# An attention block followed by a channel filter: the order of the work on every engine made anew

### Which function is being tuned?

```python
theta = einsum('bchw,kc->bkhw', x, theta_w)            # 32 channels, transposed to b, n, k
phi   = _pool2(einsum('bchw,kc->bkhw', x, phi_w))      # 32 channels, 256 pooled pixels
beta  = softmax(einsum('bnk,bkm->bnm', theta, phi), axis=-1)
g     = _pool2(einsum('bchw,kc->bkhw', x, g_w))        # 128 channels, 256 pooled pixels
o_in  = einsum('bcm,bnm->bcn', g, beta)
o     = einsum('bchw,kc->bkhw', o_in, o_w)
a     = gamma * o + x
out   = a + einsum('fc,bchw->bfhw', toeplitz1d_circular(taps, 256), a)
```

### What was edited?

No product is added or dropped. On every engine the work of an image is put in a new order, and the PSUM banks are dealt out anew. TensorE interleaves the two transposed score products with the g and theta products of the next image, splits the attention product into one with the high and one with the low probabilities, sets some low products apart from the high ones, and makes the shift product ahead of the next theta product and of the transposes of g. ScalarE now rounds x (GpSimd did) and copies theta's high part (a DMA did), and takes the high probabilities ahead of the full ones; VectorE takes over one output copy; each image is stored during the following one.

```diff
-        def thetaphi_bank(par, h):
-            return turn_ps[par] if h == 0 else tp_o_in_ps
-
-        def g_bank(par, h):
-            return g_out_ps if h == 0 else turn_ps[par]
-
-        def gT_bank(i, par):
-            bank = turn_ps[0] if is_first(i, par) else turn_ps[1 - par]
-            return bank[:, 0:M]
+        def thetaphi_bank(i, par, h):
+            return turn_ps[0] if is_first(i, par) and h == 1 else tp_g_o_in_ps
+
+        def g_bank(i, par, h):
+            if h == 0:
+                return g_out_ps
+            return turn_ps[1] if is_first(i, par) else tp_g_o_in_ps
+
+        def gT_bank(par):
+            return turn_ps[par][:, 0:M]
 
         def o_in_bank(i, par, h):
-            return scores_ps[h][:, 0, :] if is_last(i, par) else tp_o_in_ps
+            if is_last(i, par):
+                return scores_ps[h][:, 0, :]
+            return turn_ps[1 - par] if h == 0 else tp_g_o_in_ps
 
         def out_bank(i, par, h, f):
-            if f == 0:
-                return turn_ps[par if h == 0 else 1 - par]
-            return tp_o_in_ps if h == 1 and is_last(i, par) else g_out_ps
+            if h == 0:
+                return turn_ps[par] if f == 0 else g_out_ps
+            if f == 1:
+                return turn_ps[1 - par]
+            return tp_g_o_in_ps if is_last(i, par) else g_out_ps
...
-            def copy_theta_high(i, par, h):
-                sp.wait_ge(theta_hi_ready, upto(2, i, par, h + 1))
-                cols = slice(h * HALF, (h + 1) * HALF)
-                sp.dma_start(theta_aug[K:2 * K, par, cols].bitcast(F32),
-                             theta_aug[0:K, par, cols].bitcast(F32)).then_inc(theta_copied[h], 16)
...
+            def store(i, par):
+                for h in range(2):
+                    for f in range(CT):
+                        sp.wait_ge(out_evacuated[h][f], upto(1, i, par, 1))
+                sp.dma_start(out_v[2 * i + par], y[:, par]).then_inc(y_stored[par], 16)
+
             def image(i, par):
-                if has_next(i, par):
-                    for h in range(2):
-                        copy_theta_high(*following(i, par), h)
                 if has_next_but_one(i, par):
-
                     for h in range(2):
                         sp.wait_ge(x_lo_ready[h], upto(1, i, par, 1))
                     load(i + 1, par)
+                if not is_first(i, par):
+                    store(*preceding(i, par))
                 if has_next(i, par):
                     x_edges(*following(i, par))
-
-                    sp.wait_ge(out_evacuated[1][1], upto(1, i, par, 1))
-                    sp.dma_start(out_v[2 * i + par], y[:, par]).then_inc(y_stored[par], 16)
...
-            def x_high(i, par, h):
-                cols = slice(h * HALF, (h + 1) * HALF)
-                pool.wait_ge(x_loaded[h][par], 16 * (i + par))
-                pool.wait_ge(x_used, upto(2, i, par, h - 3))
-                pool.sem_inc(x_buffer_free, 1)
-                nc.gpsimd.tensor_copy(x_hi[:, par, :, cols], x_raw[:, par, :, cols]).then_inc(x_hi_ready[h], 1)
...
             def image(i, par):
                 if has_next(i, par):
-                    prob_low(i, par, 0)
-                    pool.wait_ge(theta_lo_ready, upto(2, *following(i, par), 2))
-                    prob_low(i, par, 1)
+                    for h in range(2):
+                        pool.wait_ge(theta_lo_ready, upto(2, *following(i, par), h + 1))
+                        prob_low(i, par, h)
                 if has_next_but_one(i, par):
                     for h in range(2):
-                        x_high(i + 1, par, h)
                         x_low(i + 1, par, h)
...
                 act.wait_ge(x_loaded[h][par], 16 * (i + par))
+                if not is_second(i, par):
+                    act.wait_ge(x_used[h], upto(2, i, par, -2))
                 nc.scalar.copy(x_hi[:, par, :, cols], x_raw[:, par, :, cols]).then_inc(x_hi_ready[h], 1)
...
+            def theta_copy(i, par, h):
+
+                nc.scalar.copy(theta_aug[K:2 * K, par, h * HALF:(h + 1) * HALF], thetaphi[0:K, h, :]).then_inc(theta_copied, 1)
...
             def probabilities(i, par, h):
+                nc.scalar.activation(prob[:, h], scores_ps[h][:, :, :], ACT.Exp).then_inc(prob_ready, 1)
+
+            def probabilities_high(i, par, h):
+
                 act.wait_ge(scoresT_done, upto(2, i, par, h + 1))
-                nc.scalar.activation(prob[:, h], scores_ps[h][:, :, :], ACT.Exp).then_inc(prob_ready, 1)
-
-            def probabilities_high(i, par, h):
-
                 nc.scalar.activation(prob_hi[:, h], scores_ps[h][:, :, :], ACT.Exp).then_inc(prob_hi_ready, 1)
...
             def image(i, par):
                 ni, npar = following(i, par)
-                ahead = has_next(i, par)
-                if ahead and not is_first(i, par):
-                    take_thetaphi_rest(ni, npar, 0)
+                gT_high(i, par)
+                probabilities_high(i, par, 0)
+                if has_next(i, par):
+                    theta_high(ni, npar, 0)
                 probabilities(i, par, 0)
-                probabilities_high(i, par, 0)
-                if ahead:
+                if has_next(i, par):
                     take_thetaphi_rest(ni, npar, 1)
-                    for h in range(2):
-                        theta_high(ni, npar, h)
+                probabilities_high(i, par, 1)
+                if has_next(i, par):
+                    theta_high(ni, npar, 1)
                 probabilities(i, par, 1)
-                probabilities_high(i, par, 1)
+                if not has_next(i, par):
+                    for h in range(2):
+                        o_in_high(i, par, h)
+                    for h in range(2):
+                        out_of_psum(i, par, h, 1)
+                    return
+                for h in range(2):
+                    theta_copy(ni, npar, h)
+                if has_next_but_one(i, par):
+                    x_high(i + 1, par, 0)
                 o_in_high(i, par, 0)
-                if ahead:
-                    exp_sums(ni, npar, 0)
-                else:
-                    o_in_high(i, par, 1)
-                out_of_psum(i, par, 0, 0)
-                if ahead:
-                    exp_sums(ni, npar, 1)
-                    ln_sums(ni, npar)
-                    gT_high(ni, npar)
-                out_of_psum(i, par, 1, 0)
-                out_of_psum(i, par, 1, 1)
+                for h in range(2):
+                    exp_sums(ni, npar, h)
+                ln_sums(ni, npar)
+                if has_next_but_one(i, par):
+                    x_high(i + 1, par, 1)
+                for f in (1, 0):
+                    out_of_psum(i, par, 1, f)
+                if has_next_but_one(i, par):
+                    take_thetaphi_rest(i + 1, par, 0)
...
-            gT_low(0, 0)
-            sum_thetaphi(0, 1, 0)
 
             def image(i, par):
                 ni, npar = following(i, par)
                 if not has_next(i, par):
+                    gT_low(i, par)
                     for h in range(2):
                         prob_low(i, par, h)
                     for h in range(2):
                         o_in_low(i, par, h)
-                    out_of_psum(i, par)
+                    for h in range(2):
+                        out_of_psum(i, par, h, 0)
                     return
+                if is_first(i, par):
+                    gT_low(i, par)
+                sum_thetaphi(ni, npar, 0)
+                pool_phi(ni, npar, 0)
                 if not is_first(i, par):
-                    sum_thetaphi(ni, npar, 0)
-                pool_phi(ni, npar, 0)
+                    gT_low(i, par)
+                theta_low(ni, npar, 0)
+                pool_g(ni, npar, 0)
                 sum_thetaphi(ni, npar, 1)
                 pool_phi(ni, npar, 1)
-                pool_g(ni, npar, 0)
-                theta_low(ni, npar, 0)
                 split_phi(ni, npar)
                 theta_low(ni, npar, 1)
+                pool_g(ni, npar, 1)
                 maxima(ni, npar, 0)
                 o_in_low(i, par, 0)
                 maxima(ni, npar, 1)
-                pool_g(ni, npar, 1)
-                out_of_psum(i, par)
+                out_of_psum(i, par, 0, 1)
                 o_in_high(i, par, 1)
                 o_in_low(i, par, 1)
                 shifts(ni, npar)
-                gT_low(ni, npar)
+                out_of_psum(i, par, 0, 0)
                 for h in range(2):
                     shift_rows(ni, npar, h)
...
+            def attention_input_high(i, par, h):
+
+                if h == 0 and is_first(i, par):
+                    pe.wait_ge(g_pooled, 2)
+                elif h == 0 and has_next(i, par):
+                    pe.wait_ge(out_evacuated[0][0], upto(1, i, par, 0))
                 elif has_next(i, par):
-                    pe.wait_ge(o_in_lo_ready[0], upto(1, i, par, 1))
-                bank = o_in_bank(i, par, h)
```

(141 more changed lines are left out.)

48 lines of the change are left out of this document (19 added, 29 removed).

### What did one profiled run look like?

One profiled execution on the slowest core, in us unless ns is written; L12 is line 12 of the kernel. 1 busy time (PEld: TensorE's weight loads), 2 busy tenths in 40 slices (PEclk: granted clock), 3 DMA queues, 4 the chain that ended last, 5 costly groups with the idle time before them and its releaser, 6 DMA issues.

```text
span 290.8 us, 4366 instructions
## 1 busy us (share of the span) xinstructions
PE 279.3 (96%) x1214; PEld 212.5 (73%) x1214; DVE 221.9 (76%) x388; ACT 208.3 (72%) x492; POOL 178.7 (61%) x100
## 2 busy tenths in 40 slices
PE   7698899999999999999999999999999999999985
PEld 4486677777777777777777777777777777777773
DVE  7967859778785977879697777859777795977752
ACT  3797676786967677697767769676776977677663
POOL 7055766848676684867668486766848676684200
PEclk9969999999999999999999999999999999999999
DMA  6640946467484636648463564846366484746233
GB/s 215 184 70 11 225 161 183 76 203 187 154 218 163 199 68 206 180 156 222 160 194 70 203 178 162 222 154 194 82 203 167 162 221 156 194 87 172 48 146 144
DMA packets 18137, 46.53 MB, mean 160 GB/s; under 512 B 2753, under 2 KB 3343, under 8 KB 16880
## 3 DMA queue, kind: packets, MB, share of 16 engines
q1 hardware_dynamic: 17772, 46.10, 55.8%
q10 hardware_dynamic: 276, 0.20, 0.2%
q0 software_dynamic: 80, 0.13, 0.1%
HBM read 17.37 MB, written 16.78 MB: 117 GB/s over the span
## 4 chain that ended last, share of the span: by engine, by line
PE 91%; DVE 4%; DMA 1%; ACT 1%; issue 1%; ACTq 0%; DVEq 0%
PE psY L821 9%; PE psV L718 5%; PE psV L832 5%; PE psY L832 5%; PE psY L693 5%; PE psY L694 5%; PE psY L695 5%; PE psV L694 5%; PE psV L693 5%; PE psV L695 5%; PE psY L825 5%; PE psY L718 4%; PE psX L758 4%; PE psV L837 3%; PE psZ L758 3%; PE psZ L772 3%
## 5 line engine op out<-in xcount | busy, mean ns | idle before, releaser
L358 POOL TENSOR_TENSOR prob_lo<-prob,prob_hi 128x1024 fp32r<-128x1024 f32 x30 | 71.9, 2395 | 63.8 <-DVE theta_aug L538 41.6
L345 POOL TENSOR_TENSOR x_lo<-x_raw,x_hi 128x1024 fp32r<-128x1024 f32 x30 | 72.1, 2403 | 13.3 <-DVE theta_aug L538 8.1
L417 ACT ACTIVATE psX<-psX,neg_max 128x256 f32<-128x256 f32 x64 | 28.5, 445 | 33.1 <-DVE neg_max L587 33.1
L446 ACT COPY y<-psV 128x512 f32<-128x512 f32 x32 | 18.9, 592 | 26.6 <-PE psV L837 26.5
L353 POOL CAST x_hi<-x_raw 128x1024 fp32r<-128x1024 f32 x28 | 29.1, 1038 | 13.7 <-PE psY L805 12.6
L605 DVE TENSOR_TENSOR theta_aug<-psZ,own_tile 16x512 fp32r<-16x512 f32 x32 | 20.5, 678 | 20.6 <-PE psZ L765 20.6
L417 ACT ACTIVATE psZ<-psZ,neg_max 128x256 f32<-128x256 f32 x64 | 29.5, 479 | 0.0
L532 DVE TENSOR_TENSOR thetaphi<-psY,thetaphi_rest 64x512 f32<-64x512 f32 x16 | 10.9, 683 | 17.7 <-ACT thetaphi_rest L397 17.6
L821 PE MATMUL psY<-prob_hi,gT_hi 128*128 128x512 f32 x60 | 23.6, 394 | 0.0
L821 PE MATMUL psY<-prob_hi,gT_lo 128*128 128x512 f32 x60 | 23.5, 391 | 0.0
L538 DVE TENSOR_TENSOR theta_aug<-thetaphi,theta_aug 32x512 fp32r<-32x512 f32 x32 | 21.8, 683 | 1.0
(11 more groups left out here) (150 smaller groups left out, 762.7 us busy)
## 6 DMA issues: line engine op xcount, KB each, us to landing
x_raw<-x SPq DMA_DIRECT2D x30, 512.0 KB, 5.2
out<-y SPq DMA_DIRECT2D x15, 1024.0 KB, 4.0
x_edge<-x_hi SPq DMA_DIRECT2D x64, 104.0 KB
x_edge<-x_lo SPq DMA_DIRECT2D x32, 104.0 KB
theta_aug<-theta_aug SPq DMA_DIRECT2D x30, 64.0 KB, 2.0
x_raw<-x SPq DMA_DIRECT2D x4, 256.0 KB, 4.0
out<-y SPq DMA_DIRECT2D x4, 256.0 KB, 2.1
band_rev<-ring SPq DMA_DIRECT2D x2, 128.0 KB, 4.0
```

Source lines behind the costliest of these rows:

```text
L345: nc.gpsimd.tensor_tensor(x_lo[:, par, :, cols], x_raw[:, par, :, cols], x_hi[:, par, :, cols].bitcast(F32), ALU.subtract).then_inc(x_lo_r ...
L358: nc.gpsimd.tensor_tensor(prob_lo[:, h], prob[:, h], prob_hi[:, h].bitcast(F32), ALU.subtract).then_inc(prob_lo_ready, 1)
L417: last = nc.scalar.activation(tiles[:, t, :], tiles[:, t, :], ACT.Exp, bias=neg_max[:, col:col + 1], accum_out=exp_sum[:, col:col + 1])
```

### How long did it take before?

| | |
|---|---|
| time, median of 3 runs (range) | 291.59 us (291.59 to 293.25) |
| the profiled execution: its own time, its span | 292.89 us, 290.8 us |
| granted TensorE clock, mean, as a share of full speed | 0.987 |
| busy share of the span: TensorE, VectorE, ScalarE, GpSimd | 96%, 76%, 72%, 61% |
| the chain that ended last, share by engine | PE 91%, DVE 4%, DMA 1%, ACT 1%, issue 1% |
| one image, 137.12 to 154.10 us (start of the same filter product) | 16.98 us |
| two transposes; shift product (start to the start of the next) | 0.14 us; 0.06 us |
| ScalarE: high part of theta, x32, mean; copy of an output tile, x32, mean | 617 ns; 592 ns |

### What happened to the run time?

Change in run time: -3.5%.

The changed kernel took 282.07 us (281.79 to 282.32, four runs), the kernel before 292.16 us (291.59 to 293.25, four runs): a ratio of 0.965, 95% interval 0.9615 to 0.9685. The profiled execution took 282.32 us, its span is 280.3 us.

What follows compares the result with a forecast made beforehand. TensorE, busy 96% of the span, bounds the kernel; of at most 0.7 us open an image 0.45 is won, 6.7 us over 15 images, taking 291.6 to about 285. Predicted 285.0 us, range 281.5 to 290.0.

Steps and rivals of the forecast that it cites:

- at most 0.7 us an image: TensorE's breaks between matmuls: an image recurs after 16.94 us against 16.2 of products, about 11 us open over 15 images.
- the floor of 16.2 us an image: TensorE's products of one image unbroken: 14.7 us wide matmuls, 1.1 score products, 0.3 transposes and shift product.
- 0.45 of the 0.7 us are won: TensorE's breaks in each image: 0.45 us taken as won, times 15 is 6.7 us, 291.6 to about 285.
- The waits that it named: TensorE late by 0.12 and 0.25 us at scores, 0.15 at the first low attention product, short waits for shift rows.
- The inputs arrive early because VectorE does half of theta and g ahead: VectorE's order: phi directly follows the second theta sum; most of TensorE's late inputs then arrive 0.3 to 1 us early.
- ScalarE's load rises to about 247 us and its slack will do: ScalarE gains x and theta copies, loses output copies: 208 us become about 247, 87% of the time; slack 2 us an image.
- The way to the other side: ScalarE delivers theta or row sums late, TensorE waits 0.5 us more in each image: 299 us; chance of slower 0.09.

Runs made afterwards that it cites:

- one, two and three of them: Kernel before with g's first-half pooling later on VectorE: 292.87 us; also low attention products behind both high ones: 288.16; also transposed scores parted: 290.12.

### Why was the prediction right in kind and short in size?

The main cause: in the kernel before, TensorE lost 0.72 us in each image in short breaks at late inputs, and the new orders took them away. The kernel went from 292.16 to 282.07 us. 14 images at 16.20 instead of 16.92 us are 10.1 us; the first image gave 1.2 us more, and the last one took 2.0 of it back.

Read from start to start in two neighbouring images of the kernel before (141.61 to 175.42 us), the products lost 0.41 and 0.40 us at the scores (which need phi and theta's low part), 0.20 and 0.19 at the transposed scores (which need the shift rows), and 0.25 and 0.09 at the low attention products: 0.77 on average. The changed kernel loses nothing at the first and the last of these, and 0.04 us more than before where the transposes now stand right ahead of a transposed score product. That makes 0.72.

The rows of the kernel before (start, duration, what was done, and in brackets idle time and what ended it): a weight load of TensorE that waits for a shift row, VectorE's second sum of theta and phi, and its last step for phi.

```profile
142.17 0.30 PEld L772 LDWEIGHTS psZ<-theta_aug,phi_aug 112*128 112x128 f32 x2 [0.30 <-DVE theta_aug L605]
145.00 0.68 DVE L532 TENSOR_TENSOR thetaphi<-psY,thetaphi_rest 64x512 f32<-64x512 f32 x1 [1.18 <-ACT thetaphi_rest L397]
148.37 0.41 DVE L550 TENSOR_TENSOR phi_aug<-phi_pool,phi_aug 32x256 fp32r<-32x256 f32 x1
```

The changed kernel, the same two steps of VectorE and the low part of the attention:

```profile
138.93 0.68 DVE L538 TENSOR_TENSOR thetaphi<-psY,thetaphi_rest 64x512 f32<-64x512 f32 x1
141.36 0.42 DVE L556 TENSOR_TENSOR phi_aug<-phi_pool,phi_aug 32x256 fp32r<-32x256 f32 x1
144.31 0.69 DVE L574 TENSOR_TENSOR o_in_lo<-psV,o_in_hi 128x512 fp32r<-128x512 f32 x1
```

In the kernel before phi was complete at 148.78 us, the moment at which an unbroken run would have started the scores, and too late for their weights, which an unbroken run loads 0.23 us ahead; the scores started at 149.03, 0.24 us after phi (0.10 in the next image; what the other 0.14 us went to, the profile does not show). In the changed kernel it was complete at 141.78, 0.71 us ahead of the scores.

That it is the order and not who rounds x or copies theta was shown by giving the rounding back to GpSimd and the theta copies back to the DMA queue in the changed kernel: 281.99 us, against 282.07. That the eight narrow score products are not slow because they stand in a row was shown by putting them side by side again in the changed kernel: 282.55 us, 0.96 us for the eight. Single moves were not enough: the kernel before with one, two and three of them took 292.87, 288.16 and 290.12 us, against 291.8 to 292.5 without. How much the new order of each engine gives by itself is not shown.

- "TensorE bounds the kernel, only the small breaks can be won, at most 0.7 us an image": right, and the floor of 16.2 us an image, worked out from product counts and paces, was reached (16.20). That the two agree so closely is in part luck. The forecast had 14.7 us for 64 wide products, 1.1 for eight scores and 0.3 for transposes and shift product, though its table gives only 0.20 for these (0.14 and 0.06). The changed kernel takes 14.87, 0.95 and 0.38 us, the last with the slower product behind each of them: the errors cancel.
- "0.45 of the 0.7 us are won, 6.7 us, 285.0": too little, and this is the mis-sized term. All 0.72 us were won, 10.1 us in 14 images. The forecast gives no working for the 0.45. The waits that it named were 0.12 or 0.25 us at the scores, 0.15 at the low attention, and short ones without a size for the shift rows. It left out that a break also uncovers a weight load, about 0.1 us on the product after it, so that the low attention cost 0.25 instead of 0.15 us and the scores 0.4. And no new wait of any size came in the images that repeat. The forecast had set most inputs 0.3 to 1 us early: phi was 0.71 us early and the low attention 0.78 (complete at 145.00, used at 145.77); only the first shift row was close, 0.06 us ahead of its product. The time, 282.07, was inside the range of 281.5 to 290, near its low end.
- "The inputs arrive early because VectorE does half of theta and g ahead": this agrees with the rows. In the kernel before VectorE stood idle for 1.18 us ahead of the second sum of theta and phi and then worked without a break until phi was done; in the changed kernel it does the half of theta and g in that time and starts the sum without a wait. With these two steps alone put back in the changed kernel, phi was late by 2.4 us in each image and the kernel took 342.83 us, but about 2.1 of the 2.4 us were a copy of VectorE held up beside a subtraction of GpSimd, so the run does not measure what filling the idle time is worth. With only the pooling of g's first half moved in the kernel before, phi came in time, the wait went to the next of VectorE's results, and nothing was gained (ratio 1.0044).
- "ScalarE's load rises to about 247 us and its slack will do": right, 243.3 us. But the load was not needed: the new orders are as fast with the rounding and the theta copies on GpSimd and the DMA queue, at 198.7 us of ScalarE.
- The way to the other side, ScalarE late in each image, did not occur.
- Not foreseen: the first image gave 1.2 us, and the last image took 2.0 us. Of the 2.0 us, 0.6 came up to the start of TensorE's last product (10.07 to 10.66 us from the first transposed score product; a filter product there waited 0.32 us for the low part of the transposed g) and 1.4 after it, where the last store landed 3.6 us after its issue instead of 2.2; why is open. The profiled executions also differ by 1.2 us at the start, where the one of the kernel before was granted half of the clock for longer; that is no effect of the change.

### What carries over to other kernels?

When one engine is busy nearly all of the time, work out its floor from product counts and paces: here the full reordering reached it, and the forecast that counted on part of it only was short. Then look at whether the engines that feed it have idle time ahead of the late results, and fill that. Single moves were poor tests of the full reordering here: each one brought the next late input to light, so read from the trace which wait took its place before a move is given up. A break cost more than its wait, here about 0.1 us for a weight load, and where breaks of 2.3 us came in each image a stretch at half the clock followed. When one part of a tuned order is put back, look whether the loss is that part or a collision with the parts that stayed new.

### What did the runs show of the hardware?

- In the changed kernel with theta's low part and the pooling of g put back behind the pooling of phi on VectorE, a VectorE copy in SBUF, 0.28 us alone, lasted 2.34 us beside a GpSimd subtraction of 2.46 us that had started first, and ended 0.15 us after it. The Trainium skill, "SBUF — State Buffer", "Who interferes with whom", says that some VectorE copies and GpSimd take a shared pair of ports as an exclusive lock, the later one blocked until the first ends; the trace agrees. In the kernel before, the longest of these copies took 0.285 us, in the changed kernel 0.66. In that run an order that let GpSimd start in front of VectorE's short copies made them long.
- In the same run, with breaks of 2.3 us in each image, TensorE was granted 0.50 of its clock, the lower of its two levels, in the stretch from 133.9 to 136.4 us, although it had resumed at 132.06 and had no further break; from 136.8 us it had 1.00 again. The breaks of up to 0.25 us in the kernel before left it at full clock (1.00 from 50 to 270 us).
- After a break TensorE's weight load came with the product and not 0.23 us ahead of it, and the product after that started 0.33 us later instead of 0.23. The rows are of the kernel before with the pooling of g's first half moved (loads at 150.53 and 151.22 us, products at 150.76, 151.22 and 151.55).
